# Attention and routed feed-forward in one kernel: the transposition of a batch's last value sums, one slot earlier

### What is the reference?

```python
# x: (8, 512, 128); 16 heads of d = 8
z   = layernorm(x)
z_h = z.reshape(b, t, h, d).transpose(0, 2, 1, 3)
xw  = einsum('bhtd,hde->bhte', z_h, w_att_val)
att = softmax(einsum('bhte,bhse->bhts', xw, z_h) / sqrt(d))
v   = (z @ wv_w.T + wv_b).reshape(b, t, h, d).transpose(0, 2, 1, 3)
o   = einsum('bhts,bhsd->bhtd', att, v).transpose(0, 2, 1, 3).reshape(b, t, e)
x   = x + o @ out_w.T + out_b
n   = layernorm(x)
logits = relu(n @ rw1 + rb1) @ rw2 + rb2
vals, ids = top_k(logits, 2); probs = softmax(vals)
# each token to its two experts, the first 512 places of each expert only
eo  = relu(disp @ ew1 + eb1) @ ew2 + eb2        # per expert
x   = x + sum over the two of eo[ids, place] * probs * kept
```

### What was edited?

One entry of the table moves from slot 4 to slot 3 of a batch's first group: the transposition of the sums of the batch before's last two groups, and with it VectorE's reading of it. Its place in the turns of the side banks moves ahead of the plain scores of slot 4 as well.

```diff
 SMALL = [
-    (0, 0, "qv", "act", 1, 1), (0, 2, "logit", "dve", -2, 0), (0, 4, "avT", "dve", 0, 0), (0, 6, "oT", "act", -1, 0),
+    (0, 0, "qv", "act", 1, 1), (0, 2, "logit", "dve", -2, 0), (0, 3, "avT", "dve", 0, 0), (0, 6, "oT", "act", -1, 0),
```

### What does the profiler show before the change?

How to read it: one execution, slowest core, us unless ns; L and a number is a source line. 1 busy time by engine, 2 the same in 40 slices (tenths; PEclk the granted TensorE clock), 3 DMA queues, 4 the chain that set the end, 5 groups by cost and what they waited for, 6 DMA issues and landing times.

```text
span 545.5 us, 9957 instructions
## 1 busy us (share of the span) xinstructions
PE 489.5 (90%) x3119; PEld 188.4 (35%) x3119; DVE 423.1 (78%) x999; ACT 340.9 (62%) x666; POOL 330.2 (61%) x761
## 2 busy tenths in 40 slices
PE   6599999999999999999999999999998858999920
PEld 5132223222322332232233223223222647677720
DVE  6989899988998998899989989989960531345454
ACT  2018878888788888878887887878797211222100
POOL 5965444545384658867885886678176575255540
PEclk9559999999999999999999999999999769999975
DMA  7345645465554455342643334274110001344258
GB/s 209 59 77 117 140 115 115 83 133 111 116 119 100 103 107 89 78 82 45 96 76 58 68 66 78 40 108 67 25 24 5 4 5 48 104 123 139 67 187 308
DMA packets 127916, 50.40 MB, mean 92 GB/s; under 512 B 105850, under 2 KB 120012, under 8 KB 127864
## 3 DMA queue, kind: packets, MB, share of 16 engines
q1 hardware_dynamic: 123064, 44.82, 39.2%
q0 software_dynamic: 3072, 2.52, 1.6%
q10 hardware_dynamic: 1728, 2.43, 1.2%
HBM read 13.64 MB, written 14.78 MB: 52 GB/s over the span
## 4 chain that ended last, share of the span: by engine, by line
PE 65%; DVE 13%; DMA 7%; POOL 5%; issue 4%; ACT 3%; SPq 1%; POOLq 0%; ACTq 0%; DVEq 0%
PE ps L512 18%; PE ps L480 13%; DVE neg_max L965 9%; PE ps L498 8%; PE ps L554 6%; PE ps L625 5%; PE ps L611 4%; PE ps L544 3%; ACT probs L679 3%; DMA qm<-qa 2%; PE ps L549 2%; PE ps L563 2%; PE ps L558 1%; DMA probs<-expert_rows 1%; DMA expert_rows<-q,meta 1%
## 5 line engine op out<-in xcount | busy, mean ns | idle before, releaser
L965 DVE TENSOR_REDUCE neg_max<-ps 128x1 f32<-128x512 f32 x512 | 323.3, 682 | 27.8 <-PE ps L498 25.6
L679 ACT ACTIVATE probs<-ps 128x512 f32<-128x512 f32 x512 | 275.5, 604 | 57.5 <-PE ps L480 57.1
L512 PE MATMUL ps<-probs,va 128*25 128x512 f32 x1024 | 135.6, 602 | 0.4 <-ACT probs L679 0.4
L498 PE MATMUL ps<-ks,qs 64*128 64x512 bf16 x512 | 124.9, 390 | 7.7 <-DMA qs<-qa 4.7
L480 PE MATMUL ps<-qm,ks 64*128 64x512 bf16 x512 | 113.2, 387 | 5.8 <-DMA qm<-qa 3.0
L480 PEld LDWEIGHTS ps<-qm,ks 64*128 64x128 bf16 x512 | 28.8, 93 | 169.1 <-ACT probs L679 130.8
L1289 POOL DMA_INDIRECT dispatched_rows<-rec,slot x54 | 54.0, 1000 | 16.9 <-issue 15.0
L1170 POOL TENSOR_SCALAR qa<-neg_max 128x16 bf16<-128x16 f32 x32 | 8.4, 262 | 80.4 <-DVE neg_max L965 80.3
L1334 POOL DMA_INDIRECT expert_rows<-q,meta x32 | 31.2, 975 | 34.5 <-DVE q L1033 28.7
L498 PEld LDWEIGHTS ps<-ks,qs 64*128 64x128 bf16 x512 | 34.3, 96 | 34.1 <-DVE neg_max L965 23.7
L554 PE MATMUL ps<-yT,rw_s 128*128 128x512 f32 x64 | 35.2, 639 | 1.2 <-ACT yT L713 0.8
(11 more groups left out here) (160 smaller groups left out, 565.3 us busy)
## 6 DMA issues: line engine op xcount, KB each, us to landing
expert_rows<-blank SPq DMA_DIRECT2D x16, 256.0 KB, 3.0
w<-in_L_ffn_ew_dram SPq DMA_DIRECT2D x16, 256.0 KB, 3.1
probs<-expert_rows SPq DMA_DIRECT2D x16, 256.0 KB, 5.1
dispatched_rows<-blank SPq DMA_DIRECT2D x4, 520.0 KB, 3.1
rec_l<-dispatched_rows SPq DMA_DIRECT2D x8, 260.0 KB, 3.9
x_all<-in_L_attn_x_dram SPq DMA_DIRECT2D x8, 256.0 KB, 4.8
out_dram<-probs ACTq DMA_DIRECT2D x8, 256.0 KB, 4.6
dispatched_rows<-rec,slot POOLq DMA_INDIRECT x64, 2.1
```

The source lines that it names most:

```text
L498: pe.matmul(side_bank("plain", X, 2 * u + i), qs[X % 2][head, pair, tt * P:(tt + 1) * P], ks[X % 4][head, pair, :], start=True, stop=True) ...
L512: mm = pe.matmul(acc[32 * h:32 * h + VSTEP, :], va[b % 3][:, st, at:at + VSTEP], probs[:, st, h, :], start=(n == 0 and st == 0), stop=(n = ...
L679: act.activation(probs[:, st, 2 * pair + i, :], act_bank("exp", G, 2 * j + i), ACT.Exp, scale=SCALE).then_inc(act_read, 1)
L965: v.tensor_reduce(neg_max[X % 2][:, pair, tt, i, :], side_bank("plain", X, 2 * u + i), AXIS.X, ALU.max, negate=True).then_inc(dve_read, 1)
```

### What were the times without the change?

| | |
|---|---|
| median of 3 runs | 545.39 us (544.45 to 545.45) |
| the profiled execution's own time | 547.27 us |
| its span in the profile | 545.5 us |
| TensorE matmuls busy | 489.5 us, 90% |
| VectorE busy | 423.1 us, 78% |
| ScalarE busy | 340.9 us, 62% |
| GpSimd busy | 330.2 us, 61% |
| TensorE on the chain that ended last | 65% of the span |
| VectorE on that chain | 13% |

### What was expected?

TensorE leads in the first four slots of a batch's first group, VectorE has no slack from the fourth on. Six batches at 0.4 us add 2.4 us: 545.4 + 2.4 = 547.8 us, range 545.5 to 549.2 us.

### What happened to the run time?

The edit cost 0.69% of the run time.

With the transposition in slot 3 the kernel takes 549.82 us (median of 6 runs, 548.50 to 552.07), against 545.42 us for the kernel before (6 runs, 544.45 to 546.15): a ratio of 1.0069, 95% interval 1.0045 to 1.0093. It is slower. The median lies 0.6 us above the forecast range, 545.42 us times the ratio (549.2 us) at its upper end. The profiled execution is the longest of the six.

A forecast was written before the change was run, and what follows sets the result against it.

The forecast's parts named there:

- VectorE has no gap from the fourth slot on, and TensorE pays in the eighth: First group of a batch: VectorE always busy from slot four; TensorE's score matmul idles 0.47 us in slot eight for a bank.
- a wait of some 0.3 us in each of the first four slots: First four slots of a batch's first group: TensorE leads, VectorE waits some 0.3 us a slot for its next scores.
- The transposes end at 185.15 us, VectorE stands 0.35 us, 0.4 us a batch in six batches, 2.4 us: Slot four's moved transposes: VectorE, free at about 184.81 us, waits; TensorE's eighth-slot stall ends about 0.4 us later, six times.
- Batch 1 has no routing and so some slack: Batch 1's first group: no routing yet for VectorE, so batch 1 is left out of the six batches losing 0.4 us.
- The earlier read frees the bank sooner and halves the stall of the eighth slot: Eighth slot, six batches: 0.47 us stall halves, 1.4 us gained, 544.0 us; chance of faster by over 0.2%: 0.12.

### Why was the prediction right in direction and mechanism, and too small?

**The main cause.** The change makes VectorE, the engine that sets the pace in this group, stand 0.36 us in each of six batches for transposes that TensorE has only just issued; the stretches with these six waits lose 3.06 us of the 3.45 us by which the attention ends later, and the kernel takes 0.69% longer (interval 0.45 to 0.93%). With the earlier transposes kept and VectorE's two short routing steps put in front of the read, the six waits vanish, the attention loses 0.33 us instead of 3.51 us between ScalarE's first and last copy of the sums to `av`, and the kernel takes 1.0005 times the time before (0.9986 to 1.0024).

**"VectorE has no gap from the fourth slot on, and TensorE pays in the eighth"** held. In the batch that the prediction read, the last wait of TensorE for a bank ends 0.48 us later than before, and is about as long as it was (0.43 us against 0.47 us at the matmul). The prediction also gave VectorE a wait of some 0.3 us in each of the first four slots; the trace before has it in the first three, and none in the fourth, where the change acts.

**"The transposes end at 185.15 us, VectorE stands 0.35 us, 0.4 us a batch in six batches, 2.4 us"** named the step and sized it too small. The transposes began and ended where it had them, 0.99 us and 1.64 us behind the start of the fourth slot's value matmuls. But it let VectorE go on at their shown end, and the read starts 0.11 us behind it. VectorE could have gone on 1.21 us after the start of its maxima, as it did before, and the read starts 1.65 us after it: 0.44 us, of which the trace shows 0.36 us as a wait, since the profile shows the last maximum ending 0.08 us after the next instruction could start. A batch then loses 0.45 to 0.61 us, 0.51 us in the mean, 3.06 us in six; where the last 0.07 us of that mean come from stays open. The Trainium skill says on its page "Perfetto Trace Analysis" ("Per-engine timelines") that a semaphore's way to the other engines lies behind the profiled end of an instruction; the trace agrees, with the 0.11 us just named, though the end of a matmul is modelled in the profile.

**"Batch 1 has no routing and so some slack"** was nearly right: VectorE waits 0.41 us there, and the batch lost 0.13 us. Not foreseen were 0.34 us in a later group of batch 3, and about 1.7 us at the first experts of the profiled execution, where matmuls ran at a granted clock of 0.83 instead of 1.00 after a wait for a DMA. The prediction's 2.4 us is thus 3.45 us at the end of the attention, and 3.8 us by the ratio of the runs (0.0069 times 545.4 us).

**"The earlier read frees the bank sooner and halves the stall of the eighth slot"**, the way to a faster kernel, did not come about: VectorE's chain up to the release is one string of work without gaps, so a read that stands earlier in it moves nothing but its own wait. Even with the routing steps put ahead, when the read still stands ahead of the fifth slot's maxima and no longer waits, nothing was gained (1.0005 times the time before).

**The rival that the prediction did not name**, a loss on TensorE's side by the turn of the bank, is real, but the changed kernel shows nothing of it. With the transposes early and VectorE reading them late, as before the change, TensorE stood 1.25 us a batch for the bank (1.54 us at its weight load) and the kernel took 3.05% longer; with only VectorE's read moved early, VectorE stood 0.91 us and the kernel took 1.95% longer (1.09 to 2.80%). Each half alone is worse than both together. The Trainium skill, page "TensorE: Matmul & The Clock Gate" (section "Architectural detail: the array is 16× 32×32, not 1× 128×128"), says that VectorE works strictly in its order; the runs agree: in the changed kernel the first routing step, whose input was written by 184.18 us, came at 186.71 us, behind the reciprocal that waited, and with the program's order turned round it ran ahead of it.

### What carries over to other kernels?

When a producer is moved earlier, look at what the consumer does in its program between the moment it is free and the moment the producer is done; on an engine without slack a read directly behind its producer stands for whatever is left of the producer's time, and a little independent work put between hides it (here two routing steps of 0.2 us). Move the producer alone, or the reader alone, only after looking at who waits for the buffer that it now holds longer. A short wait is paid in full where its engine sets the pace, and not where the engine has slack: 0.36 us shown in the trace cost 0.51 us in each of six batches, and 0.41 us cost 0.13 us in batch 1.

### What did the runs show of the hardware?

A wait of TensorE cost more than its length where its granted clock fell behind it. With only the transposes moved early, TensorE's matmuls stood 1.25 us for a bank; the granted clock was then 0.80 and 0.64 in two stretches of 3 us, 0.50 in the microsecond of them shown here, and pairs of scores took 0.61 us instead of 0.39 us.

```profile
196.00:197.00 1.00, 1.00 (x6) 0.55 (x6) 1.00 (x2) 0.61 (x3) 0.89 (x3) 0.50 0.00 0
```

The length of the stand alone does not tell when this happens. With only the read moved early, the matmuls stood 1.43 us in each of batches 2 to 7. In batches 2 and 3 the clock fell (0.69 in batch 3, from 189 to 192 us), and the batch lost 2.47 and 2.37 us; in batches 4 to 7 it stayed at 1.00 behind the same stand, and the batch lost 0.88 to 1.03 us. In the changed kernel the stand of 0.43 us in the eighth slot was followed by 1.00:

```profile
190.00:193.00 3.00, 2.57 (x20) 0.84 (x18) 3.00 (x8) 1.98 (x5) 2.34 (x7) 1.00 0.47 87
```

In the first experts' matmuls, a stand of 1.01 us went by at 1.00 and one of 2.43 us was followed by 0.83. What else decides is not shown here. The two levels are 1.2 GHz (0.50) and 2.4 GHz (1.00); values between are read here as a mean over the stretch.
